# Cross block of a decoder kernel: the up projection with the context chunks stationary

**Trace summary.** One profiled execution on the slowest core, in us unless ns is written; L12 is line 12 of the kernel. 1 busy time (PEld: TensorE's weight loads), 2 busy tenths in 40 slices (PEclk: granted clock), 3 DMA queues, 4 the chain that ended last, 5 costly groups with the idle time before them and its releaser, 6 DMA issues. The chain is left out here.

```text
span 1677.9 us, 28756 instructions
## 1 busy us (share of the span) xinstructions
PE 1539.8 (92%) x9992; PEld 1255.3 (75%) x9992; DVE 843.9 (50%) x1630; ACT 712.0 (42%) x1995; POOL 223.6 (13%) x296
## 2 busy tenths in 40 slices
PE   5999999846999999999999987999999999999997
PEld 4889998834555555555555545999999999999997
DVE  6877886424544444544444424554444454444342
ACT  4333433316676766766666724432222222222211
POOL 1000000003222232222322212310000000000000
PEclk9999999556999999999999997999999999999998
DMA  5434443786888788888788862321010111111010
GB/s 164 149 126 148 148 134 118 272 327 202 246 251 248 241 255 253 261 249 245 239 258 256 262 204 69 111 72 55 20 41 25 35 30 30 31 30 40 1 40 30
DMA packets 179828, 248.23 MB, mean 148 GB/s; under 512 B 76386, under 2 KB 105186, under 8 KB 179758
## 3 DMA queue, kind: packets, MB, share of 16 engines
q1 hardware_dynamic: 179758, 247.24, 46.9%
HBM read 180.86 MB, written 59.80 MB: 143 GB/s over the span
## 5 line engine op out<-in xcount | busy, mean ns | idle before, releaser
L1405 ACT ACTIVATE arena<-p_ph,p_b_col 128x400 f32<-128x400 f32 x128 | 76.2, 595 | 388.3 <-PE p_ph L55 388.1
L1505 DVE TENSOR_TENSOR arena<-arena,p_pg 128x400 f32<-128x400 f32 x128 | 73.0, 570 | 318.0 <-ACT arena L1405 315.2
L977 ACT ACTIVATE p_sc<-p_sc,p_nmax 100x100 f32<-100x100 f32 x512 | 185.5, 363 | 47.8 <-DVE p_nmax L1025 47.8
L53 PE MATMUL p_pout<-p_hg_hi,p_w_lo 128*128 128x400 f32 x512 | 183.2, 358 | 0.8 <-DVE p_hg_lo L1511 0.7
L1187 PE MATMUL p_px<-p_cn,p_gt 128*100 128x512 f32 (+1 forms) x384 | 180.1, 620 | 0.5 <-ACT p_gt L997 0.5
L53 PE MATMUL p_ph<-p_xnt_hi,p_w_lo 128*128 128x400 f32 x512 | 178.8, 349 | 0.0
L54 PE MATMUL p_ph<-p_xnt_lo,p_w_hi 128*128 128x400 f32 x512 | 177.9, 347 | 0.0
L55 PE MATMUL p_ph<-p_xnt_hi,p_w_hi 128*128 128x400 f32 x512 | 177.8, 347 | 0.0
L55 PE MATMUL p_pout<-p_hg_hi,p_w_hi 128*128 128x400 f32 x512 | 176.2, 344 | 0.0
L54 PE MATMUL p_pout<-p_hg_lo,p_w_hi 128*128 128x400 f32 x512 | 176.2, 344 | 0.0
L1163 PE MATMUL p_pup<-p_ct,p_xnt 128*100 128x360 f32 (+1 forms) x512 | 164.7, 474 | 0.0
(11 more groups left out here) (208 smaller groups left out, 3002.4 us busy)
## 6 DMA issues: line engine op xcount, KB each, us to landing
p_ct<-in_ctx_t SPq DMA_DIRECT2D x32, 1444.0 KB, 7.6
p_cn<-in_ctx_n SPq DMA_DIRECT2D x32, 1280.0 KB
rel_scratch<-p_rs SPq DMA_DIRECT2D x10, 2000.0 KB, 11.2
p_rel<-rel_scratch SPq DMA_DIRECT2D x128, 156.2 KB
p_w_raw<-in_w SPq DMA_DIRECT2D x32, 256.0 KB, 2.8
p_xt<-in_x SPq DMA_DIRECT2D x8, 800.0 KB
q_scratch<-p_q SPq DMA_DIRECT2D x8, 800.0 KB, 3.7
p_q_all<-p_q SPq DMA_DIRECT2D x32, 200.0 KB, 3.8
```

What stands on the lines that cost most here:

```text
L53: nc.tensor.matmul(out, w[1], x[0], start=first, stop=False)
L977: last = nc.scalar.activation(sc[:, h, :], sc[:, h, :], ACT.Exp, bias=nmax[:, h:h + 1], scale=SCALE, accum_out=sums[:, h:h + 1])
L1405: nc.scalar.activation(h[:, f % 2, :], p_h[f % 2][:, 0:GT], ACT.Gelu, bias=b1_col[:, f:f + 1]).then_inc(gelu_ok, 1)
L1505: nc.vector.tensor_tensor(h[:, f % 2, :], h[:, f % 2, :], p_g[:, 0:GT], ALU.mult).then_inc(mul_ok, 1)
```

**Old kernel.**

| what | value |
|---|---|
| median of 3 runs | 1685.28 us (1683.7 to 1686.97) |
| the profiled execution: its own time, its span | 1679.68 us, 1677.9 us |
| TensorE busy, matmuls / weight loads | 1539.8 us (92%) / 1255.3 us (75%) |
| VectorE, ScalarE, GpSimd busy | 843.9, 712.0, 223.6 us |
| 450 to 650 us: TensorE matmuls, ScalarE, clock, DMA share | 185.07 of 200 us, 133.94 us, 0.98, 0.80 |
| 650 to 850 us: the same | 186.57 of 200 us, 134.71 us, 0.97, 0.82 |

**Task.**

```python
x = x + attention(layernorm(x))              # 16 heads, relative positions, gated global memory
# cross block; ctx is [32, 722, 512]
xn = layernorm(x)
h = einsum('eth,efh->etf', xn, ctx)          # up:   [32, 100, 722]
g = gelu(h, approximate=True)
x = x + einsum('etf,efh->eth', g, ctx)       # down: [32, 100, 512]
x = x + experts(layernorm(x))                # top 2 of 8 experts
```

**Modification.** The stationary and the streaming operand of the up projection are exchanged: each of six chunks of context positions (five of 128, one of 82) is stationary, and the 100 tokens stream. Its output has context positions on partitions, four chunks in one PSUM bank and two in another. ScalarE's gelu writes straight to `gt`, in one instruction of 128x400 and two of 100 columns; the transposes of `g`, their copies, the tile `g` and two semaphores go. The waits that hung on those semaphores hang on `sum_ok`, `xtev_ok`, `dn_ok` and `gelu_ok` instead.

```diff
@@ -35,7 +35,6 @@
 C = 722
 CF, CR = C // P, C % P
 CC = CF + 1
-CHALF = 362
 E, EF = 8, 256
 FC = E * EF // P
 MAX_REL = 512
@@ -786,7 +785,6 @@
         xnt = sb("xnt", [P, DC, T])
         ct = [sb(f"ct{n}", [P, DC, C]) for n in range(2)]
         cn = [sb(f"cn{n}", [P, CC, D]) for n in range(2)]
-        g = sb("g", [T, C])
         gt = sb("gt", [P, CC, T])
         x2 = sb("x2", [T, D])
 
@@ -797,7 +795,6 @@
         p_xt = ps("pxt")
         p_up = [ps("pup0"), ps("pup1")]
         p_s = [p_x2, p_o, p_up[0], p_up[1]]
-        halves = (slice(0, CHALF), slice(CHALF, C))
         p_n = [p_pt[0], p_pt[1], p_o, p_up[0]]
 
         ld_wo, ld_bo, ld_qk, ld_rel, ld_v, ld_mem, ld_x = (
@@ -812,8 +809,7 @@
         o_ok, xb_ok, x1_ok, stats_ok, mv_ok, var_ok, rstd_ok, xn_ok, xres_ok = (
             s3(n) for n in ("o_ok", "xb_ok", "x1_ok", "stats_ok", "mv_ok", "var_ok", "rstd_ok", "xn_ok", "xres_ok"))
         xt_ok, xtev_ok = s3("xt_ok"), s3("xtev_ok")
-        up_ok, gelu_ok, gt_ok, gtev_ok, dn_ok, x2_ok = (
-            s3(n) for n in ("up_ok", "gelu_ok", "gt_ok", "gtev_ok", "dn_ok", "x2_ok"))
+        up_ok, gelu_ok, dn_ok, x2_ok = (s3(n) for n in ("up_ok", "gelu_ok", "dn_ok", "x2_ok"))
 
         def after(b, n):
 
@@ -984,21 +980,14 @@
                             act.wait_ge(x2_ok, b)
                         nc.scalar.activation(xres[:], x1[:], ACT.Copy).then_inc(xres_ok, 1)
                         if after(b, 1):
-                            act.wait_ge(gt_ok, 2 * b)
-                        for n, cols in enumerate(halves):
-                            act.wait_ge(up_ok, 2 * b + n + 1)
-                            nc.scalar.activation(g[:, cols], p_up[n][0:T, 0:cols.stop - cols.start],
-                                                 ACT.Gelu_apprx_tanh).then_inc(gelu_ok, 1)
-                    b = i
-                    if there(b):
-                        act.wait_ge(gt_ok, 2 * b + 1)
-                        if after(b, 1):
                             act.wait_ge(dn_ok, b)
-                        nc.scalar.activation(gt[:, 0:4, :].rearrange("p c t -> p (c t)"), p_xt[:, 0:4 * T],
-                                             ACT.Copy).then_inc(gtev_ok, 1)
-                        act.wait_ge(gt_ok, 2 * b + 2)
-                        nc.scalar.activation(gt[:, 4, :], p_att[:, 0:T], ACT.Copy)
-                        nc.scalar.activation(gt[0:CR, CF, :], p_att[0:CR, T:2 * T], ACT.Copy).then_inc(gtev_ok, 1)
+                        act.wait_ge(up_ok, 2 * b + 1)
+                        nc.scalar.activation(gt[:, 0:4, :].rearrange("p c t -> p (c t)"), p_up[0][:, 0:4 * T],
+                                             ACT.Gelu_apprx_tanh).then_inc(gelu_ok, 1)
+                        act.wait_ge(up_ok, 2 * b + 2)
+                        nc.scalar.activation(gt[:, 4, :], p_up[1][:, 0:T], ACT.Gelu_apprx_tanh)
+                        nc.scalar.activation(gt[0:CR, CF, :], p_up[1][0:CR, T:2 * T],
+                                             ACT.Gelu_apprx_tanh).then_inc(gelu_ok, 1)
 
                 def split():
                     act.wait_ge(ld_wo, DMA)
@@ -1122,8 +1111,8 @@
 
                 def attention(b):
                     pe.wait_ge(ld_v, DMA * (b + 1))
-                    if after(b, 2):
-                        pe.wait_ge(gtev_ok, 2 * (b - 1))
+                    if after(b, 1):
+                        pe.wait_ge(sum_ok, b)
                     pe.wait_ge(ptev_ok, HG * (b + 1))
                     for n in range(HG):
                         for j in range(HP):
@@ -1147,7 +1136,7 @@
                 def x1_t(b):
                     pe.wait_ge(xn_ok, b + 1)
                     if after(b, 1):
-                        pe.wait_ge(gtev_ok, 2 * b - 1)
+                        pe.wait_ge(xtev_ok, b)
                     for c in range(DC):
                         last = nc.tensor.transpose(p_xt[:, c * T:(c + 1) * T], xn[:, c * P:(c + 1) * P], ident[0:T, 0:T])
                     last.then_inc(xt_ok, 1)
@@ -1155,25 +1144,16 @@
                 def up(b, par):
                     pe.wait_ge(xtev_ok, b + 1)
                     pe.wait_ge(ld_ct[par], turn(b, par))
-                    for n, cols in enumerate(halves):
+                    for n, chunks in enumerate((range(4), range(4, CC))):
                         scores_out(b + 2, n + 2)
                         if after(b, 1):
                             pe.wait_ge(gelu_ok, 2 * (b - 1) + n + 1)
-                        for c in range(DC):
-                            last = nc.tensor.matmul(p_up[n][0:T, 0:cols.stop - cols.start], xnt[:, c, :],
-                                                    ct[par][:, c, cols], start=c == 0, stop=c == DC - 1)
+                        for k in chunks:
+                            r = P if k < CF else CR
+                            for c in range(DC):
+                                last = nc.tensor.matmul(p_up[n][0:r, k % 4 * T:(k % 4 + 1) * T], ct[par][:, c, k * P:k * P + r],
+                                                        xnt[:, c, :], start=c == 0, stop=c == DC - 1)
                         last.then_inc(up_ok, 1)
-
-                def gelu_t(b):
-                    for c in range(4):
-                        if c in (0, 2):
-                            pe.wait_ge(gelu_ok, 2 * b + 1 + c // 2)
-                        last = nc.tensor.transpose(p_xt[:, c * T:(c + 1) * T], g[:, c * P:(c + 1) * P], ident[0:T, 0:T])
-                    last.then_inc(gt_ok, 1)
-                    if there(b + 1):
-                        pe.wait_ge(sum_ok, b + 2)
-                    nc.tensor.transpose(p_att[:, 0:T], g[:, 4 * P:5 * P], ident[0:T, 0:T])
-                    nc.tensor.transpose(p_att[0:CR, T:2 * T], g[:, CF * P:C], ident[0:T, 0:T]).then_inc(gt_ok, 1)
 
                 def down(b, par):
                     scores_out(b + 3, 0)
@@ -1182,7 +1162,7 @@
                     pe.wait_ge(ld_cn[par], turn(b, par) * 2)
                     for c in range(CC):
                         if c in (0, 4):
-                            pe.wait_ge(gtev_ok, 2 * b + 1 + c // 4)
+                            pe.wait_ge(gelu_ok, 2 * b + 1 + c // 4)
                         r = P if c < CF else CR
                         last = nc.tensor.matmul(p_x2[0:T, :], gt[0:r, c, :], cn[par][0:r, c, :],
                                                 start=c == 0, stop=c == CC - 1)
@@ -1199,7 +1179,7 @@
 
                     for stage, b in ((scores, i + 2), (lambda b: softmax_t(b, range(2)), i + 1), (x1_t, i),
                                      (lambda b: softmax_t(b, range(2, HG)), i + 1), (lambda b: down(b, 1 - par), i - 1),
-                                     (attention, i + 1), (lambda b: up(b, par), i), (project, i + 1), (gelu_t, i)):
+                                     (attention, i + 1), (lambda b: up(b, par), i), (project, i + 1)):
                         if there(b):
                             stage(b)
                     if final(i):
```

**Predicted.** The prediction took TensorE to bound the cross block: up 0.45 us shorter in 32 rows saves 14 us, of which 10 are kept, giving 1675 us, range 1660 to 1705.

**Effect.** About level: a run takes 0.36% more time than it did.

The kernel became slower: 1689.83 us against 1683.79 us of the kernel before on the same chips (medians of 9 runs each), a ratio of 1.0036 with a 95% interval of 1.0025 to 1.0047. The forecast was 1675 us and faster.

The account below looks back on a forecast made before the run.

Parts of the forecast that it names:

- the path loses 0.45 us x 32 rows, 14 us: Cross block: up gets 0.45 us shorter in each of 32 rows, taking 14 us off TensorE's path.
- 10 of them kept: Cross block: part of the 14 us is given back in waits before the x1 transposes, leaving 10 us.
- A pass of up was put at 88 ns: Up projection: 48 passes at the gelu transposes' 88 ns each, weight loads hidden, 4.2 us instead of 4.66.
- the saving of 0.45 us a row: Up projection in the cross block: 4.2 us after the change against 4.66 us before, in each row.
- The forecast's way to slower: Up: weight loads hide only 51 ns, 139 ns a pass, 64 us more, about 1749 us; slower by over 0.2%: chance 0.22.
- this buffer: Wait before the x1 transposes, 19.9 us in 21 rows: where GpSimd is still busy, a quicker TensorE waits longer.
- The gelu transposes were free: Cross block: removing them gains nothing, as the scores behind them wait 0.45 us for VectorE's x1.

**Why the prediction was wrong: the cross block came out even, and the experts' loop moved.**

**The main cause.** The kernel is 0.36% slower (1.0025 to 1.0047) because its longer instruction stream puts the head of the experts' loop, which the change does not touch, just ahead of the border of a 16 KB instruction fetch. At each of the two jumps back TensorE runs one matmul and then stands idle for 3.1 us, waiting for nothing that the profile shows, and behind that its clock is at the lower level for 4.8 us (at the first jump): the loop's pass takes 163.5 us instead of 158.3. The kernel before with 53 idle instructions put ahead of that loop shows the same kind of wait (2.84 and 2.50 us) and takes 1.0051 (1.0036 to 1.0065) times as long as without them; the changed kernel with 32 such instructions has no such wait and takes 1.0005 (0.9994 to 1.0016) times as long as the kernel before. Both runs leave the code of the cross block alone, and it takes 590.6 us in both. That the border of a fetch is what the loop's head meets is read from these shifts and from the packets of instructions, one of which moves about 3 us ahead of the stalled matmul (3.1 us in the changed kernel, 2.6 us in the one before with 53 idle instructions); the border itself stands in no view. The Trainium skill, on the page "Runtime: NRT & Kernel Launch", section "Instruction fetch mechanics", has pieces of 16 KiB with 256 instructions, a sequential prefetch, and a stall after a taken branch whose target is not among the pieces at hand. The packets of 16 KB, the shift by 53 and the waits of 1.3 to 1.8 us at every jump agree. The same section of the Trainium skill calls the cost of crossing a border mostly hidden. Here, right behind a jump, the crossing took 3.3 us (3.56 us between two matmuls against 0.28), so the measurement decides.

**The step that failed in the forecast's direction.** The forecast looked at the cross block alone and took the rest of the kernel as fixed: "the path loses 0.45 us x 32 rows, 14 us", and 10 of them kept. The stages show the cross block at 592.1 us before and 591.1 after, and the experts at 632.0 and 644.0. The forecast did not count the instructions that the change adds, and the row that would have warned was there: in the trace before, TensorE is idle for 1.48 and 1.71 us at the head of the experts' loop, for no reason that the profile shows ("issue"). The measured 1689.83 us lies within the stated 1660 to 1705 us, but that is luck: the cross block, where all of the gain was to come from, gave 1.0 us, and the time was lost in a stage that no term of the sum covers.

**The term that was mis-sized.** A pass of up was put at 88 ns, from the gelu transposes with the same 128 stationary and 100 streamed columns. It measured 108 ns, up 5.17 us instead of 4.2, longer than the 4.66 us of before instead of shorter. So the saving of 0.45 us a row was a cost of 0.51 us. A transpose is no stand-in for an fp32 product: the load of 128 columns shows 185 ns in the products and 139 in the transposes. With 64 stationary columns and the same 100 streamed ones the pass falls to 89 ns, which shows that the stationary columns set the 108 ns. The Trainium skill, page "TensorE: Matmul & The Clock Gate", section "LDWEIGHTS (loading the stationary operand)", puts a load at the number of its columns over 1.2, in ns, which by estimate is 107 ns for 128; by that rule the product's 108 ns agree, and the transposes' 88 ns do not. The forecast's way to slower, that the weight loads do not hide, named this mechanism, with 139 ns a pass and 64 us in all; right in kind, it was too large in the pass (108 ns) and in the total (the cross block is no longer than before).

**What became of the 0.5 us.** 0.21 us came back at once: the projection's first pass, which took 0.50 us behind the long streams, takes 0.29 us behind the short ones. The undisturbed row is 0.22 us longer, 18.55 against 18.33 us. The mean row is not, 19.1 us in both. The wait of the x1 transposes fell by 0.26 us a row (19.9 to 14.4 us in 21 rows; with 53 idle instructions in the kernel before it is 20.8 us, with 32 in the changed one 14.5 us), since in part of the rows they wait on the chain over GpSimd and the load of x. The forecast had this buffer, for a quicker TensorE that gains less; it worked for a slower one that loses less. That this wait is what absorbs it is read from the traces; no run isolated it.

**What held.** The gelu transposes were free: they stood where the scores wait for x1. With six idle transposes put back where they had stood, an undisturbed row kept its 18.55 us, the wait of the scores fell from 19.3 to 8.4 us in 21 rows, and the kernel took 0.9989 (0.9979 to 0.9999) of the time before. ScalarE lost three copies a row and was busy 26 us less in all (712.0 to 685.7 us), and the cross block was no shorter for it.

**What stays open.** The traces differ by 10.7 us in the experts' stage between the changed kernel and the same with 32 instructions, the ratios by about 5 us. Whether the cost of a jump varies between executions is not shown. That the loop stands 309 instructions later, 53 within a piece, is an estimate. Whether the run with idle transposes is really faster than the changed kernel with its loop moved (0.9989 and 1.0005, with intervals that overlap) is open too.

**What to carry to other kernels.**

Where a change alters the number of instructions ahead of a loop, compare the stages that it does not touch, and look at the loop heads for idle time that the profile puts down to "issue"; a few idle instructions ahead of the loop, in a wait that is there anyway, tell whether a difference of some tenths of a per cent is the change's or the loop's place. For an fp32 product with about 100 streamed columns, 128 stationary columns cost 108 ns a pass here, so exchanging the operands saved nothing against 361 columns streamed past 100 stationary ones, although it streams fewer columns in all (4800 instead of 5776 a row). Take the duration of a short product from a product, not from a transpose of the same shape.

**What the runs showed of the hardware that was not expected.**

- At each jump back of the experts' loop TensorE stood idle for 1.3 to 1.8 us in every kernel traced, and for 2.5 to 3.1 us more one matmul later in the two kernels whose head, by the estimate above, lies just ahead of a fetch's border. In the changed kernel the wait takes 3.3 us of the longer pass, and the rest, 2.4 of 5.7 us (163.5 against 157.8 us), goes with the granted clock, which was 0.92 of 2.4 GHz in the 45 us around the jump and 1.00 there with the 32 idle instructions.
- With 64 instead of 128 stationary columns in up and 64 partitions in down, TensorE was as busy from 650 to 850 us (183 against 181 us), the granted clock was 0.91 instead of 0.98, and the kernel took 1.0113 of the time before. After a wait of 0.90 us the clock was at the 1.2 GHz level through the whole of the next down, 10.5 us. Whether the lighter up or the lighter down brings the clock down, no run separates.
